# A DRAM table of early edge rows with 512-byte rows in place of 256-byte rows

## The chip, the cores and the metric

One core of one Trainium2 chip runs the whole program. The metric is the device time of one execution in microseconds; the time before is the median of three runs. One further execution was recorded by the hardware profiler, and all rows below come from it.

## The reference, cut to what matters

A graph of 12500 nodes with 64 features and 200000 edges, sorted by `dst`, goes through two blocks with a residual connection:

```python
h = relu(layernorm(x))
x = x + gnn0(h)          # two SAGE convolutions: mean over dst of rows [src], two linear maps
h = relu(layernorm(x))
# second block: one message per edge, mean by sender
inp = concat([h[src], h[dst], edge_attr_64])     # 200000 x 192
msg = relu(inp @ W1 + b1) @ W2 + b2
out = x + segment_mean(msg, src)
```

`edge_attr_64` has 200000 rows of 64 float32, 256 bytes each.

## The kernel before

Edges are cut into 53 blocks of 3840 (30 tiles of 128 edges). Inside a block the edges are put in slots by the window of their source node: 49 windows of 256 nodes, 128 slots each, so 6272 slots a block. The seven groups of a block are seven windows each. The stages run one after the other: `setup`, a projection, `conv1` (which also sorts: it works out every edge's slot), a projection `conv2_in`, `conv2`, the second norm, a projection `edge_in`, `sum_edges` (the edge stage), and a last projection `edge_out`.

Conv1 and conv2 gather by matmul with one-hot matrices. For each group VectorE makes the one-hot `hot_t` (line 1320) from a slot row that SyncE loads, spread over all partitions, from the DRAM table `slot_rows` (line 1081). Three home buffers serve seven groups, so SyncE waits for the one-hot of an earlier group before it loads the next row. In conv1 a block's slot row is itself made one block ahead: it is turned by TensorE, copied by ScalarE and stored to `slot_rows` by SyncE (`store_row`, line 970); SyncE waits for that store before it loads the block's rows. VectorE, TensorE and ScalarE work through written-out orders, block after block; GpSimd gathers rows for some windows (line 1137).

For most blocks the edge stage computes a row per edge, scatters it by slot into a ring in DRAM (`sorted_edges`), and reads it back by group. For ten blocks, the early ones, the raw rows of `edge_attr_64` are scattered ahead of time into the DRAM table `early_sorted`, one region of 10112 rows (6272 slots and 3840 spare rows) for each. That is done in three steps:

- Clear. In conv1, in the blocks 1 to 10 of SyncE's loop, `clear_early` (line 1083) follows the loads of a block and fills the slots of one early region with zeros from a tile of 112 floats a partition, repeated `n` times (line 1087).
- Scatter. The class `Early` loads chunks of six tiles (line 502) into four buffers `early_rows`, and GpSimd scatters one tile an instruction (line 512): 30 tiles in `conv2_in`, four after each block's gathers in conv2, 30 in the second norm, and the rest in `edge_in`, at whose end `wait_all` waits for all of them.
- Load. In the edge stage SyncE loads a group's rows, for early groups from `early_sorted` (lines 1589 and 1592): for each of 128 partitions the rows of seven windows, which lie next to each other. TensorE turns them (line 1670) and multiplies them by the weights. Each round of 42 groups has seven early ones; the first seven groups of all are early too. SyncE runs ahead of the use by the seven buffers of `edges` and waits until VectorE (line 1883) or TensorE is done with the buffer's last content.

The clear and the slot rows' store and loads, and all loads of the edge stage, go through SyncE's one queue, in the order of its program.

Of the kernel before, what the change touches and what calls it, by code (L numbers as in the profile page):

```python
# [5 lines left out]
P = 128  # L6
N = 12500
E = 200000
D = 64
# [18 lines left out]
SLOTS = SRC_WINDOWS * P  # L28
RING_ROWS = SLOTS + BE
# [3 lines left out]
ET = 6  # L33
# [18 lines left out]
ZE = 112  # L52
# [45 lines left out]
def several(n, make, s, *a):  # L98
    return [make(f"{s}{h}", *a) for h in range(n)]
# [108 lines left out]
def constants(nc, ctx, k):  # L208

    def sb(name, shape, dt=F32):  # L210
        return ctx.enter_context(nc.sbuf_tensor(name, shape, dt))

    def dram(name, shape, dt=F32):
        return nc.dram_tensor(name, shape, dt).ap()


    def sem(name):
        return ctx.enter_context(nc.semaphore(name))

    k.got_landed = several(NG, sem, "got_landed")  # L220
    k.missed_landed = {name: [sem(f"{name}_{what}_landed") for what in ("got", "other", "attr")] for name in ("missed1", "missed2", "missed3")}
    k.ident = sb("ident", [P, P])
    k.ident_b = sb("ident_b", [P, P], BF16)
    k.before_b, k.ones_b = sb("before_b", [P, P], BF16), sb("ones_b", [P, P], BF16)
    k.iota = sb("iota", [P, SW])
    k.iota_b, k.nodes_b = sb("iota_b", [P, P], BF16), sb("nodes_b", [P, SW], BF16)
    k.later_tile = sb("later_tile", [P, 2 * BT], BF16)
    k.part_no = sb("part_no", [P, 1])
    k.node_of = sb("node_of", [P, 2])
    k.spare_row = sb("spare_row", [P, BT])  # L230
    k.conv_w = dram("conv_w", [2, D, 2 * D])
    k.conv_b = [sb(f"conv{i}_b", [P, D]) for i in (1, 2)]
    k.edge_attr_w = sb("edge_attr_w", [P, 2, D])
    k.edge_b1 = sb("edge_b1", [P, D])
    k.shift_to = sb("shift_to", [P, NB])
    k.block_row = sb("block_row", [1, (2 + ES) * NB], I32)
    k.extra = sb("extra", [1, 1], I32)
    k.first_row = sb("first_row", [P, NG, FETCHED])
    k.place = sb("place", [P, NB, BT], U16)
    k.slot_src = sb("slot_src", [P, NB, SRC_WINDOWS], BF16)  # L240
    k.slot_dst = sb("slot_dst", [P, NB, SRC_WINDOWS], BF16)
    k.x = sb("x", [P, WINDOWS, D])
    k.rstd = sb("rstd", [P, WINDOWS])
    k.inv_count = sb("inv_count", [P, WINDOWS])
    k.acc = sb("acc", [P, WINDOWS + 2, D1])
    k.parts = sb("parts", [P, WINDOWS, PARTS, D], BF16)
    k.parts_table = dram("parts_table", [ROWS, PARTS * D], BF16)
    k.ids = dram("ids", [2, NB, BE], I32)
    k.b_table = dram("b_table", [ROWS + SW, PARTS * D], BF16)
    k.slot_rows = dram("slot_rows", [NB, SLOTS], BF16)  # L250
    k.dst_rows = dram("dst_rows", [NB, BE], BF16)
    k.blocks, k.pieces = dram("blocks", [3, NB], I32), dram("pieces", [2, NB * ES], I32)
    k.sorted, k.early_sorted = dram("sorted_edges", [RB * RING_ROWS, D]), dram("early_sorted", [EARLY * RING_ROWS, D])
    k.early_dst = dram("early_dst", [EARLY, SLOTS], BF16)
    k.early_landed, k.early_scattered = several(EARLY_BUFS, sem, "early_landed"), several(EARLY_BUFS, sem, "early_scattered")


# [222 lines left out]
class Early:  # L480
# [18 lines left out]
    def load_to(self, eng, c, rows):  # L499

        at = (ES * FIRST_EARLY + c) * P
        eng.dma_start(rows[:], self.attr[at:at + P]).then_inc(self.k.early_landed[c % EARLY_BUFS], 16)

    def wait_chunk(self, eng, c):

# [2 lines left out]
    def send(self, pool, c, t, rows, index):  # L508

        if t == 0:  # L510
            pool.wait_ge(self.k.early_landed[c % EARLY_BUFS], 16 * (c // EARLY_BUFS + 1))
        pool.indirect_dma_start(self.k.early_sorted, bass.IndirectOffsetOnAxis(ap=index, axis=0),  # L512
                                rows[:, t, :], None).then_inc(self.k.early_scattered[c % EARLY_BUFS], 16)


    def scatter(self, pool, tiles):

        for at in range(self.tiles, min(self.tiles + tiles, EARLY_LAST * ET)):
            self.send(pool, at // ET, at % ET, self.rows[at // ET % EARLY_BUFS], self.index[:, at:at + 1])
            self.tiles = at + 1  # L520
# [483 lines left out]
def conv(nc, k, name, sorting):  # L1004

    with ExitStack() as own:
# [63 lines left out]
        @block.sync  # L1070
        def _(sp):
            def load(b, n):
                if sorting:
                    s.store_row(sp, b)
                    sp.wait_ge(s.row_stored, 16 * (b + 1))
                for g in range(NG):
                    if n >= 1 or g >= since_row[g]:

                        sp.wait_ge(hot_t_made, NG * b + g - since_row[g] + 1)
                    n_cols = (GU - fetched[g]) * P  # L1080
                    sp.dma_start(slot_row[lane[g]][:, 0:n_cols], k.slot_rows[bass.ds(b, 1), g * GU * P:g * GU * P + n_cols].to_broadcast([P, n_cols])).then_inc(landed[g], 16)

            def clear_early(e):

                to = k.early_sorted[bass.ds(RING_ROWS * e, SLOTS), :].rearrange("(p r) d -> p (r d)", p=P)
                n = SLOTS // P * D // ZE
                sp.dma_start(to.rearrange("p (n c) -> p n c", c=ZE), wide(zero[:], 1, [P, n, ZE])).then_inc(zeros_stored, 16)

            load(0, 0)
            sp.wait_ge(zero_made, 1)  # L1090
            if sorting:
                with sp.Fori(1, 1 + EARLY) as b:
                    load(b, MANY)
                    clear_early(b - 1)
                with sp.Fori(1 + EARLY, NB) as b:
                    load(b, MANY)
                sp.wait_ge(zeros_stored, 16 * EARLY)
            else:
                to = k.sorted.rearrange("(p r) d -> p (r d)", p=P)
                pieces = RB * RING_ROWS * D // P // ZC  # L1100
                for b in range(1, NB):
                    load(b, MANY)
                    if b <= pieces:
                        sp.dma_start(to[:, (b - 1) * ZC:b * ZC], zero[:]).then_inc(zeros_stored, 16)
                    if b >= 3:
                        k.early.load(sp, BETWEEN + 2 + EACH * b // ET)
                sp.wait_ge(zeros_stored, 16 * pieces)
# [331 lines left out]
def sum_edges(nc, k, edge_attr):  # L1439

    with ExitStack() as own:
# [90 lines left out]
        def _(sp):  # L1532
# [32 lines left out]
            def take(group, before):  # L1565
# [20 lines left out]
                if before is not None:  # L1586
                    sp.wait_ge(early_turned if before.early else totaled, before.done)
                if group.early:
                    of = k.early_sorted[bass.ds(RING_ROWS * group.index, SLOTS), :]
                else:  # L1590
                    of = k.sorted[group.ring * RING_ROWS:group.ring * RING_ROWS + SLOTS, :]
                sp.dma_start(edges[r][:], of.rearrange("(i w) d -> i w d", w=SRC_WINDOWS)[:, g * GU:(g + 1) * GU, :]).then_inc(edges_landed[r], 16)
# [531 lines left out]
def program(nc, io, out):  # L2124
    k = Core()
    shape = [P, GW, D]
    with ExitStack() as ctx:
# [27 lines left out]
        with ExitStack() as own:  # L2155
            k.own = own.enter_context(nc.sbuf_tensor("own_part", [P, WINDOWS, D], F32))
            k.numbers = own.enter_context(nc.sbuf_tensor("numbers", [P, NB, 3, BT], BF16))
            k.src_window, k.src_no, k.dst_no = (k.numbers[:, :, i, :] for i in range(3))
            with nc.sbuf_tensor("centred", [P, WINDOWS, D], F32) as k.centred:
                setup(nc, k, io)  # L2160

                project(nc, k, "conv1_in", [(slice(0, 2 * D), k.conv_w[0])], feed_norm, False, k.parts_table, keep_own(k.conv_b[0]), resident=True)
            conv(nc, k, "conv1", True)
            add_missed(nc, k, "missed1", io, k.parts_table, D1, False)

            rows = [own.enter_context(nc.sbuf_tensor(f"early_rows{i}", [P, ET, D], F32)) for i in range(EARLY_BUFS)]
            index = own.enter_context(nc.sbuf_tensor("early_index", [P, EARLY * BT], U32))
            k.early = Early(k, rows, index, io["edge_attr_64"])
            project(nc, k, "conv2_in", [(slice(0, 2 * D), k.conv_w[1])], feed_mean, True, k.parts_table, keep_x, steps=True, resident=True, early=BETWEEN, tables=True)
            conv(nc, k, "conv2", False)  # L2170
            add_missed(nc, k, "missed2", io, k.parts_table, D, False)
            with nc.sbuf_tensor("centred2", [P, WINDOWS, D], F32) as k.centred:
                second_norm(nc, k, acc)
                k.own = acc[:].rearrange("p w d -> p (w d)")[:, 0:WINDOWS * D].rearrange("p (w d) -> p w d", d=D)
                project(nc, k, "edge_in", [(slice((1 - i) * D, (2 - i) * D), io["L1_gnn_W1"][i * D:(i + 1) * D, :]) for i in range(2)], feed_norm, False, k.b_table, keep_own(k.edge_b1),
                        early=EARLY_LAST)
# [26 lines left out]
```

## Time and profile before

| | us |
|---|---|
| median of 3 runs (lowest, highest) | 4146.73 (4146.60, 4149.47) |
| profiled execution, its own time | 4154.3 |
| span of the profiled execution | 4152.5 |
| TensorE, VectorE busy in the span | 3589.9 (86%), 3503.8 (84%) |
| ScalarE, GpSimd busy in the span | 2589.1 (62%), 2823.4 (68%) |
| granted TensorE clock, mean | 0.958 of full speed |

A busy share is a mean over stages that have different limits, so the rows below are read stage by stage. PE is TensorE, PEld its weight loads, DVE is VectorE, ACT is ScalarE, POOL is GpSimd, SP is SyncE. "SPq" is SyncE's queue of DMA issues: the duration beside an issue is that of the issuing, not of the transfer. A square bracket at the end of a row holds the idle time before it and what ended it.

### The profile page before, as it was taken

How to read it: one execution, taken by the hardware profiler on the slowest of the kernel's cores; microseconds unless marked ns; L12 is line 12 of the kernel's file. 1: busy time of each engine (PE TensorE's matmuls, PEld its weight loads, DVE VectorE, ACT ScalarE, POOL GpSimd, SP SyncE). 2: the span in 40 equal slices, each digit the busy share in tenths (PEclk: the TensorE clock that was granted, in tenths of full speed). 3: DMA queues.
4: the chain of work that ended last, by engine and by line, in shares of the span. 5: the costliest groups of instructions: out<-in, count | busy, mean ns of one | idle time of the engine just before them, and what ended most of it. 6: DMA issues, size and time to landing. Idle time of an engine off the chain costs nothing. (4 is left out here: it accounts for less than half of the span.)

```text
span 4152.5 us, 172178 instructions
## 1 busy us (share of the span) xinstructions
PE 3589.9 (86%) x65764; PEld 3430.7 (83%) x65764; DVE 3503.8 (84%) x6074; ACT 2589.1 (62%) x5144; POOL 2823.4 (68%) x2630
## 2 busy tenths in 40 slices
PE   3788999999997799999993489898898989897977
PEld 3677888888887699999993489898898989797977
DVE  7788999999998788888886588988888888888897
ACT  3444555555554566666663367877777777777774
POOL 1556677777775667666766577777777777777733
PEclk9899999999999899999997799999999999999998
DMA  5355333333333555545541566767676766666652
GB/s 102 94 136 134 82 85 84 83 83 81 83 84 79 151 170 173 147 128 128 129 127 48 148 174 195 214 179 215 185 205 181 206 184 202 186 193 184 196 150 65
DMA packets 513408, 589.50 MB, mean 142 GB/s; under 512 B 210808, under 2 KB 470631, under 8 KB 512636
## 3 DMA queue, kind: packets, MB, share of 16 engines
q1 hardware_dynamic: 432686, 485.86, 42.8%
q0 software_dynamic: 78976, 95.68, 9.2%
q8 instruction: 374, 6.13, 0.6%
q14 instruction: 188, 1.54, 0.1%
q10 hardware_dynamic: 1184, 0.30, 0.0%
HBM read 480.67 MB, written 100.84 MB: 140 GB/s over the span
## 5 line engine op out<-in xcount | busy, mean ns | idle before, releaser
L1627 POOL DMA_INDIRECT sorted_edges<-edge_rows,edge_index x1266 | 1234.4, 975 | 424.5 <-issue 367.0
L1252 ACT CAST conv_rows<-conv_rows_ps 128x384 bf16<-128x384 f32 x2226 | 1044.2, 469 | 713.5 <-PE conv_rows_ps L1168 706.5
L1137 POOL DMA_INDIRECT conv_got<-parts_table,conv_index x901 | 1158.3, 1286 | 419.8 <-PE conv_sums L1185 227.2
L1168 PE MATMUL conv_rows_ps<-parts,conv_hot_t 128*128 128x192 bf16 x8586 | 1083.8, 248 | 105.6 <-DVE conv_hot_t L1320 105.6
L1185 PE MATMUL conv_sums<-conv_rows,conv_hot_d 128*128 128x192 bf16 (+1 forms) x8586 | 1087.3, 248 | 0.0
L1168 PEld LDWEIGHTS conv_rows_ps<-parts,conv_hot_t 128*128 128x128 bf16 x8586 | 727.2, 98 | 128.4 <-issue 76.9
L1185 PEld LDWEIGHTS conv_sums<-conv_rows,conv_hot_d 128*128 128x128 bf16 x8586 | 752.6, 99 | 1.5
L1712 PE MATMUL edge_sums<-edge_parts,edge_hot 128*128 128x64 bf16 (+1 forms) x15582 | 565.5, 195 | 86.2 <-issue 35.2
L1712 PEld LDWEIGHTS edge_sums<-edge_parts,edge_hot 128*128 128x128 bf16 x15582 | 528.0, 98 | 107.1 <-issue 43.8
L1320 DVE TENSOR_SCALAR conv_hot_t<-conv_slot_row,node_of 128x768 bf16<-128x768 bf16 (+1 forms) x1484 | 558.4, 417 | 59.9 <-PE conv_rows_ps L1168 33.3
L1697 PE MATMUL edge_a_ps<-parts,edge_hot_t 128*128 128x64 bf16 x15582 | 527.7, 194 | 27.8 <-issue 27.3
L1697 PEld LDWEIGHTS edge_a_ps<-parts,edge_hot_t 128*128 128x128 bf16 x15582 | 493.3, 99 | 32.4 <-issue 31.1
L155 DVE TENSOR_TENSOR conv_hot_d<-conv_nodes_ps,conv_dst_of 128x1792 bf16<-128x1792 bf16 x371 | 402.4, 1085 | 89.7 <-PE conv_sums L1185 89.7
L155 DVE TENSOR_TENSOR conv_hot_d<-nodes_b,conv_dst_of 128x1792 bf16<-128x1792 bf16 x371 | 401.4, 1082 | 60.3 <-PE conv_sums L1185 60.0
L1761 ACT ACTIVATE edge_parts<-edge_a_ps 128x448 bf16<-128x448 f32 x371 | 204.5, 551 | 390.2 <-DVE edge_a_ps L1883 283.1
L155 DVE TENSOR_TENSOR edge_hot<-edge_nodes_ps,edge_src_of 128x1792 bf16<-128x1792 bf16 x371 | 400.3, 1079 | 0.0
L512 POOL DMA_INDIRECT early_sorted<-early_rows,early_index x300 | 306.8, 1023 | 131.4 <-issue 91.2
L1779 ACT ACTIVATE edge_hot_t<-edge_distance,edge_one 128x896 bf16<-128x896 bf16 x371 | 392.8, 1059 | 0.1
L1772 ACT ACTIVATE edge_distance<-edge_slot_row,edge_minus_node 128x896 bf16<-128x896 bf16 x371 | 386.6, 1042 | 0.0
L1888 DVE SCALAR_TENSOR_TENSOR edge_a_ps<-edge_a_ps,edge_parts 128x448 f32<-128x448 f32 x371 | 233.0, 628 | 121.3 <-ACT edge_parts L1761 114.5
L1185 PE MATMUL conv_sums<-conv_got,conv_hot_d 128*128 128x193 bf16 (+1 forms) x1802 | 272.6, 247 | 0.0
L1901 DVE TENSOR_TENSOR edge_parts<-edge_a_ps,edge_parts 128x448 bf16<-128x448 f32 x371 | 229.3, 618 | 20.9 <-ACT edge_parts L1766 6.0
(213 smaller groups left out, 4870.4 us busy)
## 6 DMA issues: line engine op xcount, KB each, us to landing
conv_slot_row<-slot_rows SPq DMA_DIRECT2D x583, 192.0 KB, 3.1
edge_slot_row<-slot_rows SPq DMA_DIRECT2D x371, 224.0 KB
edge_edges<-sorted_edges SPq DMA_DIRECT2D x301, 224.0 KB
edge_dst_row<-dst_rows SPq DMA_DIRECT2D x211, 192.0 KB
edge_attr<-in_edge_attr SPq DMA_DIRECT2D x210, 192.0 KB
conv_slot_row<-slot_rows SPq DMA_DIRECT2D x159, 160.0 KB
sorted_edges<-edge_rows,edge_index POOLq DMA_INDIRECT x1266
early_sorted<-conv_zero SPq DMA_DIRECT2D x10, 1568.0 KB
```

What stands on the lines that cost most here:

```text
L155: return dve.tensor_tensor(hot[:].rearrange("p u (n q) -> p u n q", q=QUAD), wide(quads(nodes), 1, shape), wide(number[:, GU * g:GU * (g + ...
L512: pool.indirect_dma_start(self.k.early_sorted, bass.IndirectOffsetOnAxis(ap=index, axis=0), rows[:, t, :], None).then_inc(self.k.early_sca ...
L1137: pool.indirect_dma_start(got[g][:, f, 0:PARTS * D], None, k.parts_table, bass.IndirectOffsetOnAxis(ap=index[h][:, g, at:at + 1], axis=0)) ...
L1168: mm = pe.matmul(rows_ps[(bs * h + i) % banks][:, at:at + PARTS * D], hot_t[home[g]][:, v, u * P:(u + 1) * P], k.parts[:, 2 * (GU * g + u) ...
L1185: mm = pe.matmul(sums[h][:, v * wide_cols:(v + 1) * wide_cols], hot_d[home[g]][:, u, v * P:(v + 1) * P], row, start=(i == 0 and u == 0 and ...
L1252: act.copy(rows[i % bufs][:, 0:n, 0:PARTS * D], rows_ps[(bs * h + i) % banks][:, 0:n * PARTS * D].rearrange("p (u d) -> p u d", u=n)).then ...
L1320: last = dve.tensor_scalar(hot_t[hot][:, v, 0:n_cols], slot_row[lane[g]][:, 0:n_cols], k.node_of[:, v:v + 1], None, ALU.is_equal)
L1627: pool.indirect_dma_start(k.sorted, bass.IndirectOffsetOnAxis(ap=index[s.part.ring][0:used, at:at + 1], axis=0), rows[j][0:used, t, :], No ...
L1697: mm = pe.matmul(a_ps[at][:, u, :], hot_t[at][:, v, u * P:(u + 1) * P], k.parts[:, 2 * (GU * g + u) + v, i, :], start=first, stop=(v == 1 ...
L1712: mm = pe.matmul(to[:, 0:n], hot[at][:, u, v * P:(v + 1) * P], parts[at][:, u, i, 0:n], start=(group.opens and w % GU == 0 and i == 0), st ...
L1772: act.activation(distance[:], slot_row[group.r][:], ACT.Square, bias=minus_node[:]).then_inc(distant, 1)
L1779: act.activation(hot_t[at][:, 1, :], distance[:], ACT.Relu, bias=one[:], scale=-1.0).then_inc(other_made, 1)
```

## The change

The table's rows become 512 bytes. A scatter takes 128 floats from each partition, the tile's row and the next one behind it in the buffer, and writes them as one table row. So that the last tile of a chunk has a row behind it, a buffer has seven rows, and the seventh is set to zero once, on GpSimd, ahead of the first scatter; GpSimd waits for those four memsets. The clear of a region covers the wider rows and repeats its tile 56 times instead of 28. The load of an early group takes the first 64 of the 128 columns, so its rows no longer lie next to each other in DRAM.

```diff
-    k.early_sorted = dram("early_sorted", [EARLY * RING_ROWS, D])
+    k.early_sorted = dram("early_sorted", [EARLY * RING_ROWS, 2 * D])
+    k.early_spare = sem("early_spare")
...
-        eng.dma_start(rows[:], self.attr[at:at + P])
+        eng.dma_start(rows[:, 0:ET, :], self.attr[at:at + P])
...
-                                rows[:, t, :], None)
+                                rows[:, t:t + 2, :].rearrange("p t d -> p (t d)"), None)
...
     def scatter(self, pool, tiles):
+        if not self.tiles:
+            for rows in self.rows:
+                pool.memset(rows[:, ET, :], 0.0).then_inc(self.k.early_spare, 1)
+            pool.wait_ge(self.k.early_spare, EARLY_BUFS)
...
             def clear_early(e):
-                n = SLOTS // P * D // ZE
+                n = SLOTS // P * 2 * D // ZE
...
-                    of = k.early_sorted[bass.ds(RING_ROWS * group.index, SLOTS), :]
+                    of = k.early_sorted[bass.ds(RING_ROWS * group.index, SLOTS), 0:D]
...
-            rows = [... f"early_rows{i}", [P, ET, D], F32 ...]
+            rows = [... f"early_rows{i}", [P, ET + 1, D], F32 ...]
```

## Rows read from the trace of the kernel before

**Rows 1.** Busy time by stretch; then granted clock, DMA share, GB/s.
```profile
core 0: us, PE busy (x) PEld busy (x) DVE busy (x) ACT busy (x) POOL busy (x), PEclk, DMA share, GB/s
177.21:406.01 228.80, 196.12 (x2453) 178.73 (x2452) 185.78 (x307) 109.68 (x288) 135.22 (x109) 0.91 0.53 134
431.33:474.17 42.84, 40.29 (x551) 36.53 (x549) 38.75 (x66) 24.46 (x64) 27.73 (x25) 1.00 0.36 83
1500.00:1700.00 200.00, 200.00 (x2405) 199.85 (x2403) 171.06 (x316) 134.57 (x298) 139.45 (x142) 1.00 0.59 170
2660.00:2740.00 80.00, 76.30 (x2024) 75.03 (x2021) 66.98 (x122) 60.23 (x97) 61.09 (x63) 1.00 0.72 206
```

**Rows 2.** SyncE's issues in conv1, in order of time.
```profile
177.21 0.67 SPq L1087 DMA_DIRECT2D early_sorted<-conv_zero  x1
...
279.50 0.60 SPq L1087 DMA_DIRECT2D early_sorted<-conv_zero  x1
280.73 3.91 SPq L970 DMA_DIRECT2D slot_rows<-conv_slot_row  x1
288.38 16.17 SPq L1081 DMA_DIRECT2D conv_slot_row<-slot_rows  x7
304.76 0.60 SPq L1087 DMA_DIRECT2D early_sorted<-conv_zero  x1
...
431.33 0.32 SPq L970 DMA_DIRECT2D slot_rows<-conv_slot_row  x1
433.42 20.96 SPq L1081 DMA_DIRECT2D conv_slot_row<-slot_rows  x7
454.89 0.32 SPq L970 DMA_DIRECT2D slot_rows<-conv_slot_row  x1
476.31 0.32 SPq L970 DMA_DIRECT2D slot_rows<-conv_slot_row  x1
```

**Rows 3.** VectorE's and TensorE's waits behind the clear of 279.50.
```profile
291.57 0.89 DVE L1320 TENSOR_SCALAR conv_hot_t<-conv_slot_row,node_of 128x768 bf16<-128x768 bf16 x2 [2.58 <-DMA conv_slot_row<-slot_rows]
292.59 0.82 PE L1168 MATMUL conv_rows_ps<-parts,conv_hot_t 128*128 128x192 bf16 x4 [3.66 <-DVE conv_hot_t L1320]
```

**Rows 4.** DMA issues of the page: count and KB each.
```profile
early_sorted<-conv_zero SPq DMA_DIRECT2D x10, 1568.0 KB
edge_edges<-early_sorted SPq DMA_DIRECT2D x70, 224.0 KB
```

**Rows 5.** Fastest and slowest of five 1 us stretches in one clear's transfer.
```profile
307.00:308.00 1.00, 1.00 (x13) 0.68 (x11) 0.20 (x1) 0.96 (x3) 0.69 (x2) 1.00 1.18 318
...
309.00:310.00 1.00, 1.00 (x15) 1.00 (x13) 0.50 (x1) 0.85 (x2) 0.94 (x1) 1.00 1.20 275
```

**Rows 6.** A stretch 4.4 us after TensorE's new start; columns as in rows 1.
```profile
297.00:298.00 1.00, 1.00 (x11) 0.95 (x10) 1.00 (x2) 0.48 (x1) 1.00 (x1) 0.50 0.44 132
```

**Rows 7.** GpSimd: groups with count, busy us, mean ns; one gather in order of time.
```profile
L512 POOL DMA_INDIRECT early_sorted<-early_rows,early_index x300 | 306.8, 1023 | 131.4 <-issue 91.2 <-DMA early_rows<-in_edge_attr 36.8 <-POOLq L2089 3.4
L1111 POOL MEMSET conv_zero<- 128x112 f32 x1 | 0.2, 192 | 56.2 <-issue 56.2
...
1404.62 0.94 POOL L1137 DMA_INDIRECT conv_got<-parts_table,conv_index  x1 [0.47 <-issue]
```

**Rows 8.** GpSimd's DMA queue from 2460 to 2760: packets, MB, share.
```profile
q0 software_dynamic: 7537, 7.74, 7.5%
```

**Rows 9.** GpSimd's last scatter in edge_in; SyncE's first load after it.
```profile
2338.04 0.96 POOL L512 DMA_INDIRECT early_sorted<-early_rows,early_index  x1 [0.30 <-issue]
...
2343.35 0.31 SPq L1546 DMA_DIRECT2D edge_attr<-in_edge_attr  x1
```

**Rows 10.** GpSimd's first scatter, in the projection conv2_in.
```profile
1334.18 1.01 POOL L512 DMA_INDIRECT early_sorted<-early_rows,early_index  x1 [28.04 <-DMA early_rows<-in_edge_attr]
```

**Rows 11.** A stretch of the load of x; columns as in rows 1.
```profile
21.00:22.00 1.00, 0.00 (x0) 0.00 (x0) 1.00 (x1) 0.00 (x0) 0.00 (x0) 1.00 1.39 218
```

**Rows 12.** SyncE's longest wait from 2460 to 4000 (us, times, longest).
```profile
SPq L1592 <- DVE edge_a_ps L1883: 490.3, 188, 9.0
```

More of the change, by code:

```diff
@@ L252, in constants @@
     k.blocks, k.pieces = dram("blocks", [3, NB], I32), dram("pieces", [2, NB * ES], I32)
-    k.sorted, k.early_sorted = dram("sorted_edges", [RB * RING_ROWS, D]), dram("early_sorted", [EARLY * RING_ROWS, D])
+    k.sorted, k.early_sorted = dram("sorted_edges", [RB * RING_ROWS, D]), dram("early_sorted", [EARLY * RING_ROWS, 2 * D])
     k.early_dst = dram("early_dst", [EARLY, SLOTS], BF16)
+    k.early_spare = sem("early_spare")
     k.early_landed, k.early_scattered = several(EARLY_BUFS, sem, "early_landed"), several(EARLY_BUFS, sem, "early_scattered")
@@ L501, in load_to @@
         at = (ES * FIRST_EARLY + c) * P
-        eng.dma_start(rows[:], self.attr[at:at + P]).then_inc(self.k.early_landed[c % EARLY_BUFS], 16)
+        eng.dma_start(rows[:, 0:ET, :], self.attr[at:at + P]).then_inc(self.k.early_landed[c % EARLY_BUFS], 16)
     def wait_chunk(self, eng, c):
@@ L512, in send @@
         pool.indirect_dma_start(self.k.early_sorted, bass.IndirectOffsetOnAxis(ap=index, axis=0),
-                                rows[:, t, :], None).then_inc(self.k.early_scattered[c % EARLY_BUFS], 16)
+                                rows[:, t:t + 2, :].rearrange("p t d -> p (t d)"), None).then_inc(self.k.early_scattered[c % EARLY_BUFS], 16)
     def scatter(self, pool, tiles):
+        if not self.tiles:
+            for rows in self.rows:
+                pool.memset(rows[:, ET, :], 0.0).then_inc(self.k.early_spare, 1)
+            pool.wait_ge(self.k.early_spare, EARLY_BUFS)
         for at in range(self.tiles, min(self.tiles + tiles, EARLY_LAST * ET)):
@@ L2164, in program @@
             add_missed(nc, k, "missed1", io, k.parts_table, D1, False)
-            rows = [own.enter_context(nc.sbuf_tensor(f"early_rows{i}", [P, ET, D], F32)) for i in range(EARLY_BUFS)]
+            rows = [own.enter_context(nc.sbuf_tensor(f"early_rows{i}", [P, ET + 1, D], F32)) for i in range(EARLY_BUFS)]
             index = own.enter_context(nc.sbuf_tensor("early_index", [P, EARLY * BT], U32))
```

## The prediction

> **What bounds the kernel now.** I read the busy shares of whole stretches first, then SyncE's order of DMA issues in the first message pass (conv1), then what VectorE and TensorE wait for there, then the waits of the edge stage. Busy shares [rows 1]: in conv2 TensorE is busy all 200 us of a 200 us window, so only TensorE's own work counts there. In the edge stage TensorE is busy 76.3 of 80 us in a stretch with early groups, the ones that read the table this change widens: they carry extra matmuls, and TensorE holds them tightly. In conv1 the picture is another. After the ten clears of the table the stage runs with TensorE and VectorE over 90% busy. While the clears run (177 to 406 us) TensorE is busy 196.1 of 228.8 us, at a mean granted clock of 0.91, and the DMA share is 0.53 against 0.36. So the clears already cost something, and the question is how.
>
> SyncE's own order answers it [rows 2]. In one block it issues seven loads of slot rows (line 1081), paced by VectorE's one-hots, then the clear (line 1087), then the store of the next block's slot row (line 970), and it may load that row only when the store has landed. With a clear in front: clear issued at 279.50, store at 280.73 (its issue alone takes 3.91 us), loads from 288.38. Without one: store at 431.33, loads from 433.42, 2.09 us later. So the store takes 288.38 - 280.73 = 7.65 us behind a clear and 2.09 us alone; the clear delays it by 5.56 us. VectorE runs out of work meanwhile [rows 3]: the next one-hot waits 2.58 us for the slot row and starts at 291.57; TensorE stands 3.66 us.
>
> The cycle is closed. From that one-hot to the next clear at 304.76 it is 13.19 us, in which VectorE makes the hot_t of groups 0 to 4 without a wait; from clear to one-hot it is 291.57 - 279.50 = 12.07 us. Sum 25.26. Over all ten clears: from 177.21 to 431.33 it is 254.1 us, 25.41 a block [rows 2]; without a clear the next takes 454.89 - 431.33 = 23.56 at the changeover and the one after it 476.31 - 454.89 = 21.42. Each clear costs 4.0 us today. The cover (VectorE's work between the clear's issue and the wait: 291.57 - 2.58 - 279.50 = 9.49 us) is already used up, so whatever the clear grows by goes onto the path whole.
>
> **The clears, doubled.** The table has twice the bytes, and `n` goes from 28 to 56 pieces of 448 bytes a partition: 3136 KB a clear instead of the 1568 KB of [rows 4]. How fast it goes is seen while one drains [rows 5]: 275 to 318 GB/s, gathers included. 1568 KB is 1.606 MB, and at these rates 5.05 to 5.84 us; the 5.56 us of delay read above lie between, so the delay is the transfer and not a fixed price of having a clear there. The second half costs the same again: 5.05 to 5.84 us, and I take the delay itself, 5.56. Ten clears, each followed by such a store and load: **+55.5 us**, bounds 50 and 58. Queued behind it on SyncE's queue are the store and then seven loads; behind the loads VectorE, in order, and behind VectorE TensorE, ScalarE and GpSimd's gathers, all of which wait for that block. The block would take 25.4 + 5.56 = 31 us.
>
> TensorE's clock could add to that. It runs at a granted clock of 0.50, the 1.2 GHz level, still at 297 [rows 6], over four us after it took up work at 292.59. If a longer stop made that phase longer, TensorE would have to fall behind VectorE to cost anything, and in the 13.19 us after the stop VectorE sets the pace without a wait. I add nothing; as upper bound I set one more microsecond a block, 10 us.
>
> **The scatters.** 300 of them, same count of instructions and of rows, 512 bytes a row instead of 256. On GpSimd one takes 1023 ns in the mean, and a gather of 384-byte rows takes 0.94 us at 1404.62 where a scatter of 256-byte rows takes 0.96 us at 2338.04 [rows 7, 9], so size does not set it: 0. (If each took twice its time, conv2 would still hide it: four a block are some 49 us more of a GpSimd that is idle 60 of 200 us [rows 1]; edge_in's tail would not, and grow by some 30 us.) On the DMA engines a packet of scattered rows costs 7.5% x 16 x 300 us / 7537 = 48 ns and carries 7.74 MB / 7537 = 1027 bytes, four rows [rows 8]. If the bytes double it, 300 x 32 x 48 / 16 = 29 us of queue time in all, most of it spread over conv2, where the work of a TensorE that never waits hides it: 0. Without that cover it would be 29 us. The one place where GpSimd closes a stage is the end of edge_in: the last scatter starts at 2338.04, and SyncE begins the edge stage at 2343.35 [rows 9]. The last scatter's landing can grow by 2 packets an engine, 0.1 us.
>
> The Trainium skill (DMA: Bandwidth & Descriptors, section Specifications) gives 512 bytes as the smallest transfer that reaches line rate, and says that below it the engine reads, modifies and writes. By that rule the scatter is what gains here, and the clears' 448-byte pieces stay on the wrong side; the sum would be up to 4 us lower, by the tail of edge_in alone. The 12 ns a row above show no such penalty.
>
> **Four memsets and a wait** on GpSimd ahead of its first scatter. 112 columns take 192 ns there [rows 7], so 64 take less: under 0.8 us for four. They run ahead of the wait for the first rows, in which GpSimd stands 28.04 us until 1334.18 [rows 10]: 0. Without that cover 0.8 us, on an engine that nothing in this stage waits for.
>
> **The early loads.** 70 loads of 224 KB [rows 4]: 128 runs of 1792 bytes become 896 runs of 256. The nearest row is the load of x, also rows of 256 bytes from DRAM: it runs at 218 GB/s with a share of 1.39 [rows 11]. By the wall, 0.229 MB takes 1.05 us; today's early stretch moves 206 GB/s at a share of 0.72 [rows 1], 286 GB/s if full, so 0.80 us. By share, a 256-byte run is 1.39 x 16 engines over 218 / 256 = 0.852 runs a ns, 26.1 ns of an engine, 896 of them over 16 engines 1.46 us. The load grows by 0.25 to 0.66 us; 70 of them, **18 to 46 us of queue time**. Where does it go? Seven loads fall into about 80 us: the share rises from 0.72 to 0.78 at most. SyncE waits 490.3 us in this stage for VectorE to free an edge buffer (line 1883) [rows 12], so it is ahead of the use. Bounds: 0 and 46 us; I take 2, near the hidden end because TensorE is idle only 3.7 of 80 us in the touched stretch and SyncE has this lead.
>
> **Sum.** 55.5 + 2 + 0 + 0 = +57.5 us on the profiled execution's own 4154.3 us (4152.5 of span and 1.8 around it), 4211.8. The median of the runs shown is 7.6 us below that execution; the same increase on it gives 4146.7 + 57.5 = **4204 us**.
>
> **Rivals.**
> (a) Early loads on the path. For it: the DMA share is 0.7 with full bursts, and the runs are seven times as many. Against: [rows 12]. If all of 18 to 46 us shows: 4220 to 4248.
> (b) The clear's delay is not proportional to its bytes. For it: the store's issue alone takes 3.91 us, which may be a wait for room that a longer clear doesn't lengthen. Against: the 5.56 us read lie within the 5.05 to 5.84 us that the bytes alone take. If half of it is fixed: +28 us, 4177. If all is: the other side, no slower than before, 4147 to 4149; it decides if the store lands within 8 us of its issue.
> (c) Scatters become cheaper and the tail of edge_in shortens. From the last scatter's end, 2339.0, to the next stage is 4.35 us; that is all there is to win: -4 on the sum, 4200. Conv2 cannot gain, with TensorE busy throughout.
> (d) The half clock lasts longer after a longer stop [rows 6]: +10, 4214.
>
> **How the numbers follow.** Forecast with (c) and (d), 4193 to 4218: 0.74. (a): 0.14. (b) half: 0.07; (b) whole: 0.05. The range takes the forecast's bounds (50 - 4 below, 58 + 10 above), the nearer half of (a), and a little of (b): 4188 to 4232. A change of 0.2% (8 us) is about what a measurement tells from none. Faster: 0.02, from (b) whole with a gain of (c). Same: 0.03. Slower: 0.95.
>
> **What the profile after would show.** Clears about 31 us apart instead of 25.4; the store's issue on line 970 some 9.5 us long; VectorE's wait for the slot row at about 8 us in ten blocks; the first scatter some 55 us later, near 1390 instead of 1334.18; conv2, edge_in and the edge stage as long as before within a few us. Wrong would be: a store that lands as early as before, an edge stage over 10 us longer, VectorE or TensorE waiting for edges from the early table, or scatters on line 512 above 1.2 us in the mean.

## The result and the profile after

| | before | after |
|---|---|---|
| median of 8 runs each (lowest, highest), us | 4151.43 (4146.60, 4155.38) | 4218.90 (4211.53, 4226.47) |
| profiled execution, its own time and its span, us | 4154.3, 4152.5 | 4208.68, 4206.9 |
| granted TensorE clock, mean | 0.958 | 0.952 |

The ratio is 1.0164, with a 95% interval of 1.0153 to 1.0175: the change costs 67.5 us of the medians. One more line of code stands in the new file above line 512, and five above the clear and all that follows, so line 1087 is now 1092, 970 is 975, 1081 is 1086, 1320 is 1325, 512 is 513 and 1592 is 1597.

First SyncE's issues in conv1, in order of time (start, duration of the issuing, line), which answer to [rows 2]:

```profile
177.29 0.67 SPq L1092 DMA_DIRECT2D early_sorted<-conv_zero  x1
...
303.46 0.60 SPq L1092 DMA_DIRECT2D early_sorted<-conv_zero  x1
304.69 9.49 SPq L975 DMA_DIRECT2D slot_rows<-conv_slot_row  x1
318.51 15.97 SPq L1086 DMA_DIRECT2D conv_slot_row<-slot_rows  x7
334.68 0.60 SPq L1092 DMA_DIRECT2D early_sorted<-conv_zero  x1
...
460.13 0.60 SPq L1092 DMA_DIRECT2D early_sorted<-conv_zero  x1
```

From a clear's issue to the loads behind it, it is 318.51 - 303.46 = 15.05 us, where it was 8.88 us before. Over all ten clears it is 15.25 us in the mean, before 9.05. The first and the tenth clear lie 282.84 us apart, nine blocks of 31.43 us; before it was 25.42. The issue of the store lasts 9.49 us instead of 3.91. I read that as a queue that has no room for it earlier; the profile itself names no cause for the length of an issue.

VectorE's and TensorE's waits behind the same clear, which answer to [rows 3]:

```profile
321.64 0.75 DVE L1325 TENSOR_SCALAR conv_hot_t<-conv_slot_row,node_of 128x768 bf16<-128x768 bf16 x2 [8.73 <-DMA conv_slot_row<-slot_rows]
322.52 0.82 PE L1173 MATMUL conv_rows_ps<-parts,conv_hot_t 128*128 128x192 bf16 x4 [9.67 <-DVE conv_hot_t L1325]
```

In the ten blocks VectorE waits 7.78 to 10.02 us here. Busy time by stretch (columns as in [rows 1], and the four stretches are the same stages in the same order):

```profile
178.00:461.00 283.00, 196.00 (x2457) 178.94 (x2456) 185.77 (x307) 109.10 (x286) 137.64 (x109) 0.83 0.61 159
493.00:536.00 43.00, 40.42 (x552) 36.57 (x550) 40.16 (x67) 24.65 (x66) 35.39 (x25) 1.00 0.33 81
1560.00:1760.00 200.00, 200.00 (x2404) 199.85 (x2402) 171.06 (x318) 134.92 (x298) 139.35 (x143) 1.00 0.61 178
2720.00:2800.00 80.00, 73.69 (x1946) 72.48 (x1946) 63.76 (x117) 57.48 (x94) 60.79 (x64) 1.00 0.72 200
```

While the clears run, TensorE does the same 196 us of work as before, but in 283 us instead of 229. Conv2 is as full as it was. In the 80 us with early groups TensorE is busy 73.69 instead of 76.30 us. That is not the wide rows' doing: in the same stretch, counted from the first early load, of the four kernels below with rows of 256 bytes it is busy 73.1 to 74.1 us.

Now GpSimd, whose scatters show how much later each stage begins; this answers to [rows 7, 9, 10]. First the order of time:

```profile
1390.43 0.41 POOL L521 MEMSET early_rows<- 128x64 f32 x4 [23.84 <-DVE early_index L550]
1394.73 1.02 POOL L513 DMA_INDIRECT early_sorted<-early_rows,early_index  x1 [3.89 <-DMA early_rows<-in_edge_attr]
...
2398.40 0.96 POOL L513 DMA_INDIRECT early_sorted<-early_rows,early_index  x1 [0.30 <-issue]
...
2403.76 0.31 SPq L1551 DMA_DIRECT2D edge_attr<-in_edge_attr  x1
```

The group of all scatters on the page of the profile after (count, busy us, mean ns, idle time before and its releasers):

```profile
L513 POOL DMA_INDIRECT early_sorted<-early_rows,early_index x300 | 306.4, 1021 | 107.4 <-issue 91.2 <-DMA early_rows<-in_edge_attr 12.7 <-POOLq L2094 3.5
```

The first scatter is 60.5 us later than before (1394.73 against 1334.18), the last one 60.4 us and SyncE's first load of the edge stage 60.4 us: what is lost is lost in conv1, and nothing is gained or lost between. A scatter takes 1021 ns, before 1023. From the first to the last early load the edge stage takes 1693.2 us against 1699.7. SyncE's waits in it for VectorE, from 2520 to 4054 (us, times, longest), answer to [rows 12]:

```profile
SPq L1597 <- DVE edge_a_ps L1888: 505.1, 191, 8.2
```

SyncE is still as far ahead of the use. So the profiled execution is 54.4 us longer than that of before: 60.5 in conv1, and some 6 us less in the edge stage. Those 6 us are spread and no gain: the same stretch takes 1708.0 us in a second profile of the changed kernel, and 1696 to 1713 us in the kernels below whose edge stage is not touched, whether their rows are wide or not.

### The profile page after: what moved, and what is told of

Its sections match the earlier page's. It is cut to its first block and busy times, and to the rows that moved or that the text cites. A ratio compares the mean times of both kernels' runs of the same rounds, so it can differ in the third digit from the quotient of the medians.

```text
span 4206.9 us, 172182 instructions
## 1 busy us (share of the span) xinstructions
PE 3588.7 (85%) x65764; PEld 3429.6 (82%) x65764; DVE 3507.9 (83%) x6074; ACT 2592.1 (62%) x5144; POOL 2887.2 (69%) x2634
## 5 line engine op out<-in xcount | busy, mean ns | idle before, releaser
L513 POOL DMA_INDIRECT early_sorted<-early_rows,early_index x300 | 306.4, 1021 | 107.4 <-issue 91.2
```

## The experiments

The theory: the longer clears alone make the loss, as each holds up the small store queued behind it, and so the seven loads, VectorE and TensorE. The rival: part of it comes from the wider rows elsewhere (scatters, early loads in short runs). Ratios are against the kernel before, run beside it on the same chip; a loss or gain in us is worked out from the ratio where it is not said to be of the medians. The index that VectorE makes when conv1 is over (1328.93 in the trace before) serves as the mark of conv1's length.

**The clears alone, doubled.** The kernel before with rows of 256 bytes, each clear followed by one of a spare table.

```diff
-                to = k.early_sorted[...]
-                sp.dma_start(...)
+                for table in (k.early_sorted, k.spare_sorted):
+                    to = table[...]
+                    sp.dma_start(...)
```

> The kernel before, with a second clear of 1568 KB into a spare table behind each of the ten clears; rows, scatters and loads stay as before. Theory 1 (the clears are the whole loss: they lie in front of the slot row's store on one queue): 6.0 us a block, +60 us, blocks 31.4 us apart, and the same ratio as the changed kernel (1.0164) within 0.1%. Rival (the loads of 256-byte runs or the 512-byte scatters cost some 7 us of the 67 measured): +60 us here, clearly under the changed kernel by 5 to 10 us. Rival (what costs is the wider region, not the bytes on the queue): about 0.

Measured: 1.0168 (1.0149 to 1.0187), 4232.30 against 4165.48 us; conv1 ends 63.7 us later, and the clears lie 31.8 us apart. SyncE's issues:

```profile
303.93 0.60 SPq L1089 DMA_DIRECT2D early_sorted<-conv_zero  x1
304.62 4.56 SPq L1089 DMA_DIRECT2D spare_sorted<-conv_zero  x1
309.81 5.00 SPq L971 DMA_DIRECT2D slot_rows<-conv_slot_row  x1
319.49 16.23 SPq L1082 DMA_DIRECT2D conv_slot_row<-slot_rows  x7
```

With no wide row anywhere, 15.56 us from clear to loads and the whole loss are there. The theory stands; the second clear's issue is now long as well (4.56 us), so a long issue belongs to whatever stands behind a large transfer on the queue and not to the store.

**The clears in halves and in quarters,** with rows of 256 bytes (halves over 20 blocks, quarters over 40), and in quarters with the changed kernel's wide rows. The same bytes, smaller pieces between store and store.

```diff
+                parts = 2        # 4 for the quarters
+                with sp.Fori(0, EARLY) as e:
+                    for part in range(parts):
+                        load(parts * e + (part + 1), MANY)
+                        clear_early(e, part, parts)
```

> The kernel before, each region cleared in two halves of 784 KB, over 20 blocks instead of 10. Theory 1: a clear costs its delay less the slack of the block; 5.56 us of delay cost 4.0 today, so the slack is 1.6 us; 2.8 us of delay cost 1.2, in 20 blocks 24 us instead of 40: -16 us, blocks 22.6 us apart. Rival (each clear has a fixed price, whatever its size): 20 x 4.0 = 80 us, +40.

> The kernel before, each region cleared in four quarters of 392 KB, over 40 blocks. Theory 1: 1.4 us of delay lie within the slack of 1.6 us; all 40 us of the clears go, about 4111 us, ratio 0.990, blocks 21.4 to 21.6 us apart. Rival (fixed price): 40 x 4.0 us, +120. Rival (DMA contention and not the order on the queue): no change, as the bytes are the same.

> The changed kernel, each region of 3136 KB cleared in four quarters of 784 KB, over 40 blocks. Theory 1: 2.8 us of delay, less 1.6 of slack, 1.2 us in 40 blocks: 48 us in place of 100, so 52 under the changed kernel and +8 on the kernel before. The rival that loads or scatters cost some 7 us in later stages adds them here: +15.

Measured: halves 0.9933 (0.9914 to 0.9952), quarters 0.9904 (0.9887 to 0.9921), wide quarters 0.9963 (0.9951 to 0.9974). The quarters came as expected, the halves and the wide quarters gained 12 us and over 20 us more than expected. SyncE's issues with halves:

```profile
266.03 0.41 SPq L1088 DMA_DIRECT2D early_sorted<-conv_zero  x1
266.68 0.64 SPq L970 DMA_DIRECT2D slot_rows<-conv_slot_row  x1
271.36 16.25 SPq L1081 DMA_DIRECT2D conv_slot_row<-slot_rows  x7
```

From clear to loads it is 5.33 us for 784 KB, and 3.91 us for 392 KB in the trace of the quarters. With 8.88 us for 1568 KB [rows 2] and 15.05 us for 3136 KB these are four points. The line through the two larger ones is 2.7 us and 6.17 us for each 1568 KB; the two smaller ones lie 0.3 and 0.5 us below it. The price of a block follows: 21.42 us without a clear [rows 2], about 22.05 with 784 KB (both kernels with such pieces), 25.42 and 31.43. So some 5 us from clear to loads are covered (4.7 to 5.1) and the rest is paid one for one: 5.33 costs 0.6 us, 8.88 costs 4.0, 15.05 costs 10.0. The expectations had this cover about right: 1.23 us to the store, 2.09 us for it alone and 1.6 us of slack are 4.9 us. They missed by the delay: with half of 5.56 us they had 6.1 us from clear to loads, and 5.33 came.

**The changed kernel with narrow clears.** Only the first 64 columns are cleared, 1568 KB in pieces of 256 bytes; the second half of a table row, which no load reads, is left as it is.

```diff
-                to = k.early_sorted[...].rearrange("(p r) d -> p (r d)", p=P)
-                sp.dma_start(to.rearrange(...), wide(zero[:], 1, [P, n, ZE]))
+                to = k.early_sorted[..., 0:D].rearrange("(p r) d -> p r d", p=P)
+                sp.dma_start(to, wide(zero[:, 0:D], 1, [P, SLOTS // P, D]))
```

> The changed kernel, its clear covering only the first 64 columns of a row (the half that the loads read): 1568 KB as before the change, in 6272 pieces of 256 bytes instead of 7168 of 448. Theory 1 (the drain's time, as rows of the trace show it for such pieces: 218 GB/s): a clear takes 7.4 us instead of 5.6 before and 11.6 now, +18 us on the kernel before, and what the loads and scatters add (2 by the prediction): +20, ratio 1.005. Rival (time goes by the number of pieces, 6272 to 7168): 10.2 us a clear, +46 to +50. Rival (it goes by bytes alone): 0 to +5.

Measured: 1.0044 (1.0029 to 1.0059), +18 us (+13.9 us at the medians); conv1 ends 15.0 us later.

```profile
283.99 0.60 SPq L1091 DMA_DIRECT2D early_sorted<-conv_zero  x1
285.21 6.53 SPq L975 DMA_DIRECT2D slot_rows<-conv_slot_row  x1
294.67 16.02 SPq L1086 DMA_DIRECT2D conv_slot_row<-slot_rows  x7
```

From clear to loads 10.68 us: the same bytes in pieces of 256 instead of 448 bytes cost 1.8 us more here and 1.5 us a block over the ten. The pieces of 256 bytes also leave gaps between them in DRAM, and no run tells the two apart. What is left of the change besides the clears is small: 18 us less 15 us in conv1, or nothing by the medians.

**The clear at another place.** The clear is issued after a block's third load, not after its last: the kernel before, the changed kernel, and the changed kernel with the narrow clear.

```diff
-            def load(b, n):
+            def load(b, n, clear=None):
...
+                    if g == 2 and clear is not None:
+                        clear_early(clear)
...
-                    load(b, MANY)
-                    clear_early(b - 1)
+                    load(b, MANY, b - 1)
```

> The kernel before, the whole clear of 1568 KB issued after the third of a block's seven loads instead of behind the last; same clears, sizes, blocks and queue. Theory 1 (order: the next block's store no longer queues behind it, and the fourth load, which now does, has a lead of some 9 us): the 40 us of the clears go, ratio 0.990, blocks 21.4 us apart. Rival (the clears hold up gathers and loads by filling the DMA engines, wherever they stand): no change, within 0.1%.

> The changed kernel, its clear of 3136 KB issued after the third of a block's loads. Theory 1: the fourth load lands behind some 11.6 us of clear where its lead is about 9, 2 to 3 us late, so 20 to 30 us of the 100 stay: -10 to -20 on the kernel before. Rival (filled DMA engines): no change against the changed kernel, ratio 1.016.

> The changed kernel, with the clear of the first 64 columns only, after the third load: the clears cost nothing, and what differs from the kernel before with its clears there is the scatter of 512 bytes and the load of 256-byte runs. By the prediction +2 us against that kernel; by the rival that the rest of the 67.5 us (some 7) comes from the early loads, +7 or more; by the rival that the scatters gain, -4.

Measured: 0.9900 (0.9878 to 0.9922), 4116.00 us; 1.0014 (0.9998 to 1.0030), 4165.54 us; 0.9907 (0.9885 to 0.9930), 4117.08 us. The first beats both kernels by moving one issue. Its issues on SyncE:

```profile
285.92 3.40 SPq L1081 DMA_DIRECT2D conv_slot_row<-slot_rows  x3
289.52 0.59 SPq L1089 DMA_DIRECT2D early_sorted<-conv_zero  x1
292.84 11.92 SPq L1081 DMA_DIRECT2D conv_slot_row<-slot_rows  x4
305.39 0.33 SPq L970 DMA_DIRECT2D slot_rows<-conv_slot_row  x1
```

The busy times of its stretch with the clears (columns as in [rows 1]):

```profile
178.00:392.00 214.00, 201.08 (x2740) 182.31 (x2738) 202.22 (x340) 122.22 (x320) 157.83 (x121) 1.00 0.61 151
```

The store's issue takes 0.33 us again, and the ten clears lie 21.4 us apart, as blocks without a clear do: the clear is covered by the loads, which run three buffers ahead of VectorE. TensorE's clock is full throughout, where it was 0.91 [rows 1] and 0.83. VectorE's waits at the one-hots for slot rows are 0.8 us in the whole execution. At this place even 1568 KB are free.

The wide clear is not free there, and this expectation missed (-10 to -20 us were expected; +6 came by the ratio, +9 at the medians). Its issues on SyncE:

```profile
293.42 0.59 SPq L1094 DMA_DIRECT2D early_sorted<-conv_zero  x1
296.00 16.82 SPq L1086 DMA_DIRECT2D conv_slot_row<-slot_rows  x4
```

VectorE at the one-hots of the load behind that clear:

```profile
309.10 0.68 DVE L1326 TENSOR_SCALAR conv_hot_t<-conv_slot_row,node_of 128x640 bf16<-128x640 bf16 x2 [4.80 <-DMA conv_slot_row<-slot_rows]
```

Here it is the fourth load of the block, the one behind the clear, that comes 4.8 us late, and no longer the next block's loads behind the store: 3136 KB outlast the lead of three buffers. Half of the bytes do not.

The first and the third kernel differ in nothing but the scatters, the early loads, the memsets and the size of a clear's pieces; they differ by 1.1 us at the medians, 0.0007 in the ratios with intervals of 0.002 to either side. So the wide rows cost nothing outside of conv1 that can be measured; a cost under some 10 us could hide in these intervals.

**The early loads twice, and a load for every group.** Both start from the third kernel above. The one loads each of the 70 early groups a second time, into a spare tile that nobody reads; the other loads 224 KB in runs of 256 bytes for all 371 groups.

```diff
+                if group.early:                      # left out in the second kernel
+                    wait_positive(sp, tile_landed, ...)
+                    sp.dma_start(tile[:], of...)
```

> The changed kernel with the clear of the first 64 columns behind the third load (the clears cost nothing there), and behind each of the 70 early loads a second load of the same rows into a spare tile that nothing reads: 70 x 1.05 to 1.46 us, 74 to 102 us of queue time more, all in the stretches with early groups. Theory 1 (the early loads lie hidden: SyncE runs ahead and TensorE sets the pace): 0 to +5 us on that kernel, ratio to the kernel before 0.990 to 0.992. Rival (queue time in these stretches shows): +30 to +100, ratio 0.997 to 1.014.

> The same kernel, with such a second load (256-byte runs, from the first region of the early table) behind the edge load of all 371 groups: 390 to 540 us of queue time over 1700 us, so a DMA share of 0.92 to 1.0 where it is 0.69 now. Here the cover should run out: by theory 1 +20 to +100 us on that kernel, with waits for loads that neither trace shows now. If it is still hidden (under +10), the early loads' 256-byte runs have far more room than was reckoned.

Measured: 0.9958 (0.9939 to 0.9977) and 1.0390 (1.0367 to 1.0413); against the 0.9907 that they start from, +21 and +200 us. The 70 extra loads were expected at 0 to 5 us if all is hidden and at 30 to 100 if it is on the path; what came lies between, so both readings missed. SyncE's wait for VectorE from 2460 to 3900 in the kernel that they start from (us, times, longest):

```profile
SPq L1597 <- DVE edge_a_ps L1888: 451.3, 164, 8.4
```

The same with the 70 extra loads, and two of TensorE's waits there:

```profile
SPq L1598 <- DVE edge_a_ps L1895: 365.8, 136, 8.3
...
PE edge_a_ps L1709 <- issue: 34.6, 32, 2.4
PE edge_attr_ps L1657 <- issue: 34.1, 9, 5.5
```

SyncE's wait, which is its lead, shrinks by 85 us in this window, which holds 53 of the 70 extra loads. Over the whole edge stage it shrinks from 546.1 to 465.5 us, 1.15 us for each of the 70 loads, in the 1.05 to 1.46 us that the prediction gave such a load. No wait of TensorE names a load; its idle time under "issue" in the window, where the profile shows no cause, grew from 88.8 to 101.8 us. Why 21 us of the 81 show in the time stays open. For the change itself this gives an estimate from above: its loads grew by 18 to 46 us by the prediction, and a quarter of that would be 4 to 11 us; measured is 1.1.

With a load for every group the cover is gone. SyncE's waits in the same stretch:

```profile
SPq L1601 <- DMA edge_again<-early_sorted: 355.0, 140, 5.4
...
SPq L1598 <- DVE edge_a_ps L1894: 7.2, 16, 1.1
```

VectorE's longest wait for a load there:

```profile
DVE edge_hot_t L1879 <- DMA edge_slot_row<-slot_rows: 153.9, 91, 3.9
```

VectorE now waits for slot rows in the edge stage, and SyncE no longer waits for VectorE (7.2 us). Part of this is the experiment's own: with one spare tile SyncE waits 355 us for the last extra load.

**The changed kernel once more,** unchanged, to see whether the 7 us between the 60.5 us of the trace and the 67.5 us of the medians come back.

> The changed kernel as it is, timed once more beside the two above. By the profile the clears take 60.5 us and by the kernels with hidden clears the rest of the change takes 1: +62, ratio 1.0148. The first timing gave 1.0164. If it is 1.0164 or more again, some 5 us lie in what the profiled executions don't show.

Measured: 1.0140 (1.0117 to 1.0164), +59.9 us at the medians; conv1 ends 61.4 us later. The 7 us of the first timing did not come back, and its interval just overlaps this one. What the trace locates, 60.5 us or 1.0146, lies inside the second interval and just below the first.

## Why the prediction held, and where it was off

The forecast was 4204 us with 4188 to 4232, slower; 4218.9 us came. The direction, the mechanism and the place were right. One term was mis-sized. That the range held is in part luck: 4218.9 lies just above the 4193 to 4218 that the prediction gave its own mechanism (its bounds add up to 4217), in the room that it kept for half of rival (a), and that rival did not come.

- **The clears, +55.5 us: mechanism right, size off.** The step that failed is "the second half costs the same again", with the 5.56 us of delay and the bounds 50 and 58. Measured is 6.17 us more between clear and loads, 6.0 us more a block, 60.5 us in all, outside these bounds. Two things were wrong in it. The delay of 5.56 us is not the whole transfer. The store is issued 1.23 us after the clear and takes 2.09 us alone, 3.32 us together, while the line through the two larger sizes begins at 2.7 us. So about 0.6 us of a clear drain unnoticed ahead of the store; this is worked out from that line and not seen by itself. The second half has no such head start and is paid whole. And the check by rate was loose: the 275 to 318 GB/s of [rows 5] hold other transfers too (the prediction names the gathers), while the second half adds 1.606 MB in 6.17 us, 260 GB/s. A price read behind a cover must be split into the covered part and the rest before it is doubled.
- **"Each clear costs 4.0 us today": right.** Taking the clears out of the store's way gives back 41 us of 4156.66 (0.9900), ten times 4.1.
- **Clock, 0 with an upper bound of 10: right.** A block grew by 6.0 us where its loads came 6.17 us later, so nothing was added behind them, and the work at half clock after a stop did not grow clearly either, as the last section shows.
- **The scatters, 0: right.** 1021 against 1023 ns, and no gain at the end of edge_in: from the last scatter's start to the first load 5.36 us, before 5.31. Rival (c), -4 us, is out. The queue's price was near. In 200 us of conv2 with 52 such scatters each, GpSimd's queue (packets, MB, share), before from 1500 to 1700:

```profile
q0 software_dynamic: 4564, 6.17, 14.7%
```

After, from 1560 to 1760:

```profile
q0 software_dynamic: 4544, 7.82, 16.8%
```

  The share grows by 2.1% of 16 engines, 67 us of one engine for 52 x 128 rows: 10 ns a row, beside the 12 ns (48 ns for four rows) that a row of 256 bytes took in the edge stage and that the prediction added as the dearer case. It stays hidden under TensorE's full conv2. The Trainium skill (DMA: Bandwidth & Descriptors, section Specifications) names 512 bytes as the size from which a transfer reaches line rate, and a read-modify-write below it; by it the wider row would be cheaper to write for its bytes. These scatters do not show that: twice the bytes took about twice the time, 22 against 12 ns. What speaks for smaller pieces being dearer is the narrow clear, 1.5 us a block for 256 against 448 bytes.
- **The memsets, 0: right.** 0.41 us, inside the wait for the first rows.
- **The early loads, +2: near.** 1.1 us is measured, not to be told from nothing, and rival (a), 4220 to 4248 for 18 to 46 us on the path, is out by the pair of kernels with the clear moved. That the lead of 490 us hides the loads is shown for this change and not for more: 70 further loads did cost 21 us.
- **Rival (b),** a fixed price of a clear, is out: 2.7 us are fixed and covered, all else goes with the bytes.
- **The base.** The three runs shown gave 4146.7 us, the eight beside the result 4151.4. Of the 14.9 us by which the forecast was short, 4.7 are this, 5.0 the clears; the early loads, costed 1 us too high, go the other way. Some 6 us of the first timing were found at no place, and the second timing does not have them. The profiled execution of the changed kernel, 4208.68 us, was faster than all eight executions beside it.

The marks named ahead came nearly all: clears 31.4 us apart (about 31), the store's issue 9.49 us (9.5), the wait 7.78 to 10.02 us (about 8), the first scatter at 1394.7 (1390).

## What to carry to other kernels

A large transfer that nobody waits for is priced by what is queued behind it: look up the next small store or load on the same queue and who waits for it, and, before making it smaller, try moving the large one ahead of loads that have buffers to spare. It must fit into their lead: 1568 KB did here, 3136 KB did not. When a transfer that is partly covered grows, split its price first: here some 5 us from clear to loads were covered and every microsecond above was paid whole, so halving gained more and doubling cost more than in proportion. A queue's issue that lasts long (0.32, 3.91, 9.49 us for the same store) is the sign to look for here.

## What the runs showed that was not expected

The stop grew from about 3.5 us to almost 10 us, and still TensorE had no clearly longer phase of work at half clock behind it. Stretches of one microsecond around two such stops in the changed kernel (columns as in [rows 1]); the first is the stop of 9.67 us, after which work begins at 322.52:

```profile
315.00:316.00 1.00, 0.00 (x0) 0.00 (x0) 0.00 (x0) 0.00 (x0) 0.88 (x1) 0.55 1.16 305
...
324.00:325.00 1.00, 1.00 (x8) 0.94 (x7) 1.00 (x2) 0.34 (x1) 0.00 (x0) 0.50 0.25 72
325.00:326.00 1.00, 1.00 (x17) 0.97 (x16) 1.00 (x4) 0.14 (x1) 0.00 (x0) 0.83 0.10 36
```

The next one is a stop of 9.93 us, after which work begins at 353.77:

```profile
358.00:359.00 1.00, 1.00 (x10) 0.94 (x9) 1.00 (x3) 0.48 (x1) 1.00 (x1) 0.50 0.34 114
359.00:360.00 1.00, 1.00 (x16) 1.00 (x14) 1.00 (x3) 0.00 (x0) 1.00 (x1) 0.76 0.26 83
```

The granted clock falls to 0.50, the 1.2 GHz level, while the engine still stands (0.55 from 315 to 316). It is back some 3 us after work began at the first stop, and over 5 us after at the second, as it was after the stop of 3.66 us before the change, where it was still at 0.50 up to 298 [rows 6]. So a single stop says little. Summed in stretches of half a microsecond over all ten stops, TensorE's work at half clock is 42.4 us before the change, and 39.4 and 45.7 us in the two profiles of the changed kernel; its idle time at half clock is 5.4, 66.4 and 67.0 us. The granted clock of 0.83 over the whole stretch is thus a mean over longer stops, not over more matmuls at half clock.
